# Attention with a top-k of each row in a 64-image vision tower: one left-over tile for two images, norm sums on ScalarE and GpSimd, scores on row halves, nine steps an image

### What is the reference?

```python
def tok(x, ln_gamma, ln_beta, W, b):          # x [64, 3, 224, 224]
    parts = [x] + [_shift2d(x, 8 * s[2], 8 * s[0]) for s in shifts]   # four diagonal shifts
    patches = ...                             # [B, 196, 3840], patches of 16 x 16 x 15
    mu, var = mean and variance of patches over the last axis
    xn = (patches - mu) * rsqrt(var + 1e-5) * ln_gamma + ln_beta
    return einsum('bnp,dp->bnd', xn, W) + b   # [B, 196, 192]

def attn(x, w_qkv, scale, w_out, b_out):      # 12 heads of 64
    q, k, v = heads of x @ w_qkv
    dots = einsum('bhid,bhjd->bhij', q, k) * scale[None, :, None, None]
    se = dots.mean(axis=1, keepdims=True)
    dots = where(diag, -inf, dots)
    keep = the top int(196 * 0.75) = 147 of each row of dots
    dots = where(keep, dots, -inf) + se
    out = einsum('bhij,bhjd->bhid', softmax(dots), v)
    return out.reshape(b, n, h * dh) @ w_out + b_out

def ffn(X, slot_params, scale, W_down, b_down, W_up, b_up):   # soft mixture: 8 experts x 4 slots
    Xn = l2_normalize(X, axis=-1)
    sp = l2_normalize(slot_params, axis=1) * scale
    logits = einsum('bmd,dnp->bmnp', Xn, sp)
    D = softmax(logits, axis=1); C = softmax over the 32 slots
    X_tilde = einsum('bmd,bmnp->bnpd', Xn, D)
    H = gelu(einsum('bnpd,ndh->bnph', X_tilde, W_down) + b_down)
    Y_tilde = einsum('bnph,nhd->bnpd', H, W_up) + b_up
    return einsum('bnpd,bmnp->bmd', Y_tilde, C)

h = tok(x, ...)
h = h + attn(layernorm(h), ...)
h = h + ffn(layernorm(h), ...)
```

### What was edited?

- Slots: an image has nine slots of two 128-row tiles. Two are of kind C01 (tokens 0 to 127 of one head to a tile) and one of kind C2 (tokens 128 to 191, two heads to a tile) for every four heads. The last 4 tokens of all heads of images b and b + 1, b even, form one tile, in rows 0 to 47 and 64 to 111, that VectorE takes with slot 8 of image b. VectorE has nine steps an image as before.
- Scores: the products of a head contract over 64 rows, each head from its own half of the partitions of q and k; the copy of q into a zero-padded layout by DMA (`qz`, 768 DMAs) is gone. The left-over tile is made of column halves.
- The head mean is made with the diagonal added once; one spread unit an image instead of two.
- Layer norm statistics: the sums come from ScalarE (`accum_out` of the copy, and of a Square with the negative mean as bias) and GpSimd, not from VectorE's bn_stats and bn_aggr.
- The slot block runs two images behind instead of one, the tokens two images ahead; the other engines have nine steps an image instead of ten. Rings of z, mn, rs, rv have six slots, v and qT two buffers, hb three. GpSimd's two long additions for the token statistics are cut into pieces of 56 rows.

```diff
--- before.py
+++ after.py
...
-DUOS = [None]
-for _pp in range(PAIRS // 2):
-    DUOS += [((2 * _pp, 0), (2 * _pp, 1)), ((2 * _pp + 1, 0), (2 * _pp + 1, 1)), ((2 * _pp, 2), (2 * _pp + 1, 2))]
-SLOTN = len(DUOS)
-TURNS = SLOTN - 1
+C01, C2, LEFT = "tokens 0 to 127", "tokens 128 to 191", "left-over tokens of two images"
+TURNS = 9
+LSLOT = TURNS
+KINDS = [C01, C01, C2] * 3 + [LEFT]
 RING = 4
-COPIED = [(0, 1), ()] + [(g,) for g in range(2, SLOTN)]
-UNITS = 14
-U_TX, U_QK, U_SE, U_SPREAD, U_V = 0, 1, 7, 8, 10
+ZRING = 6
+UNITS = 13
...
+def slot(b, g):
+    return (2 * TURNS + 1) * (b // 2) + (TURNS + 1) * (b % 2) + g
+def copied(b, g):
+    return slot(b, g) + 1
+def lagging(b, g, lag):
+    return (b, g - lag) if g >= lag else (b - 1, TURNS + g - lag)
...
+TOKEN_PLAN = {
+    0: {0: [(1, 0, 24)], 1: [(1, 24, 48)], 5: [(2, 0, 6)], 6: [(2, 6, 14)], 7: [(2, 14, 24)], 8: [(2, 24, 48)]},
+    "later": {2: [(2, 0, 10)], 3: [(2, 10, 14)], 4: [(2, 14, 22)], 5: [(2, 22, 28)], 6: [(2, 28, 31)], 7: [(2, 31, 41)], 8: [(2, 41, 48)]},
+}
...
-        z = [sb(f"z{i}", [128, 2, TOK]) for i in range(RING)]
-        mn = [sb(f"mn{i}", [128, 2]) for i in range(RING)]
-        rs = [sb(f"rs{i}", [128, 2]) for i in range(RING)]
-        rv = [sb(f"rv{i}", [128, 2]) for i in range(RING)]
-        pT = sb("pT", [TC, 2, HEADS, TOK])
+        z = [sb(f"z{i}", [128, 2, TOK]) for i in range(ZRING)]
+        mn = [sb(f"mn{i}", [128, 2]) for i in range(ZRING)]
+        rs = [sb(f"rs{i}", [128, 2]) for i in range(ZRING)]
+        rv = [sb(f"rv{i}", [128, 2]) for i in range(ZRING)]
+        pT = sb("pT", [TC, 2, HEADS, TOK + REST])
...
-        S = [ps(f"S{i}", [128, 512]) for i in range(2)]
+        S = ps("S", [128, 2, 512])
...
+            def spread_q(n):
                 sp.wait_ge(proj_out, n * UNITS + U_QK + PAIRS)
                 for s in range(2):
                     rows = slice(s * DH, (s + 1) * DH)
...
+                    sp.dma_start(ql[n % 2][rows, :].rearrange("p (a r) -> p a r", a=PAIRS)[:, :, s * REST:(s + 1) * REST],
+                                 qT[n % 2][rows, :, RC * DH:TOK]).then_inc(q_spread, 16)
...
+            def mean_scores(n):
+                bank, q, k = unit_bank(n, U_SE), qT[n % 2], kT[n % 2]
                 pe.wait_ge(proj_out, n * UNITS + U_QK + PAIRS)
...
+                for p in range(PAIRS):
+                    mm(bank[:, 0:TOK], q[:, p, 0:128], k[:, p, :], start=(p == 0), stop=False)
+                mm(bank[:, 0:TOK], id_mean[:], diag_b[:, 0, :], start=False, stop=True)
+                for p in range(PAIRS):
+                    last = mm(bank[0:TOK - 128, TOK:2 * TOK], q[:, p, 128:TOK], k[:, p, :],
+                              start=(p == 0), stop=(p == PAIRS - 1))
                 last.then_inc(proj_mm, 1)
...
+            def spread_mean(n):
+                bank = unit_bank(n, U_SPREAD)
                 pe.wait_ge(proj_out, n * UNITS + U_SE + 1)
...
+                r = DH * (n % 2)
+                for j, (lo, cols) in enumerate(((0, 128), (r, RESTALL))):
+                    o_ap = bank[lo:lo + cols, j * TOK:(j + 1) * TOK]
+                    mm(o_ap, dup[:, j, 0:cols], se_nat[:], start=True, stop=False)
+                    last = mm(o_ap, id_se[:, 0:cols], diag_b[:, 1 + j, :], start=False, stop=True)
                 last.then_inc(proj_mm, 1)
...
+            def scores01(b, g):
+                q, k = qT[b % 2], kT[b % 2]
+                if g:
+                    pe.wait_ge(x_copied, copied(b, g - 1))
+                elif b:
+                    pe.wait_ge(x_copied, copied(b - 1, TURNS - 1))
+                pe.wait_ge(proj_out, b * UNITS + U_QK + PAIRS)
+                for t in range(2):
+                    p, cols = 2 * (g // 3) + t, slice(t * TOK, (t + 1) * TOK)
+                    for s in range(2):
+                        rows = slice(s * DH, (s + 1) * DH)
+                        mm(S[:, s, cols], q[rows, p, 0:128], k[rows, p, :], start=True, stop=False)
+                    for s in range(2):
+                        last = mm(S[:, s, cols], id_b[:], diag_b[:, 0, :], start=False, stop=True)
+                        if t == 1:
+                            last.then_inc(scored, 1)
+            def scores2(b, g):
+                q, k = qT[b % 2], kT[b % 2]
+                pe.wait_ge(x_copied, copied(b, g - 1))
+                for t in range(2):
+                    p = 2 * (g // 3) + t
+                    for s in range(2):
+                        rows = slice(s * DH, (s + 1) * DH)
+                        mm(S[t * DH:(t + 1) * DH, s, 0:TOK], q[rows, p, 128:RC * DH], k[rows, p, :],
+                           start=True, stop=False)
+                for s in range(2):
+                    last = mm(S[:, s, 0:TOK], id_b[:], diag_b[:, 1, :], start=False, stop=True)
                 last.then_inc(scored, 1)
...
+            def scores_left(n):
+                bank = left_unit(n)
+                pe.wait_ge(proj_out, n * UNITS + U_SE + 1)
+                pe.wait_ge(q_spread, (n + 1) * 16 * QDMAS)
+                for p in range(PAIRS):
+                    for e in range(2):
+                        mm(bank[e * DH:(e + 1) * DH, 0:TOK], ql[e][:, p * DH:(p + 1) * DH], kT[e][:, p, :],
+                           start=(p == 0), stop=False)
+                mm(bank[:, 0:TOK], id_b[:], diag_b[:, 2, :], start=False, stop=True).then_inc(left_mm, 1)
+            def turn_probs(b, g):
+                if slot(b, g):
+                    pe.wait_ge(p_copied, slot(b, g))
+                pe.wait_ge(normed, copied(b, g))
                 gate(pe)
                 for jc in range(2):
...
+                    for j in range(tiles_of(g)):
+                        last = nc.tensor.transpose(PTB[0:TC, jc * 256 + j * 128:jc * 256 + (j + 1) * 128],
+                                                   z[slot(b, g) % ZRING][:, j, jc * TC:(jc + 1) * TC], idf[:])
                 last.then_inc(p_turned, 1)
...
+            def attend(b, pp):
+                if b or pp:
                     pe.wait_ge(av_out, b * 3 + pp)
...
+                pe.wait_ge(p_copied, copied(b, 3 * pp + 2) if b % 2 else copied(b, LSLOT))
...
+            def step(b, g):
+                n, m, f = b + 1, b - 1, b - 2
+                now, ahead, past, ffn = b < B, n < B, 0 <= m < B, 0 <= f < B
+                if now and g in (1, 4, 7):
+                    scores2(b, g + 1)
+                if now and g in (2, 5):
+                    scores01(b, g + 1)
+                if ahead and g == 8:
+                    scores01(n, 0)
+                if g == 0:
+                    if ffn:
+                        out_proj(f)
+                    if now:
+                        vv(b, 0)
+                        vv(b, 1)
+                if g == 1:
+                    if now:
+                        vv(b, 2)
+                        vv(b, 3)
+                    if past and m % 2:
+                        attend(m, 1)
+                if g == 2 and past:
+                    turn_probs(m, 8)
+                if g == 3:
+                    if ffn:
+                        turn_xf(f)
+                    if past:
+                        attend(m, 2 if m % 2 else 0)
+                    if ahead and b:
+                        turn_tokens(n)
+                    if ahead and b:
+                        qk(n, 0)
+                        qk(n, 1)
+                    if ffn:
+                        slot_logits(f)
+                if g == 4:
+                    if past and m % 2 == 0:
+                        attend(m, 1)
+                    if ahead and b == 0:
+                        turn_tokens(n)
+                    if ahead:
+                        for p in ((2, 3) if b else (0, 1)):
+                            qk(n, p)
+                if g == 5:
+                    if past and m % 2 == 0:
+                        attend(m, 2)
+                    if ahead:
+                        for p in ((4, 5) if b else (2, 3)):
+                            qk(n, p)
+                    if ffn:
+                        turn_cd(f)
+                if g == 6:
+                    if ffn:
+                        mix(f)
+                    if ahead and b:
+                        mean_scores(n)
+                    elif ahead:
+                        qk(n, 4)
+                        qk(n, 5)
+                    if ffn:
+                        down(f)
+                if g == 7:
+                    if ahead and b == 0:
+                        mean_scores(n)
+                    if now and b % 2:
+                        attend(b, 0)
+                if g == 8 and ffn:
+                    up(f)
+                for k, lo, hi in TOKEN_PLAN.get(b if b == 0 else "later", {}).get(g, ()):
+                    if b + k < B:
+                        tokens(b + k, lo, hi)
+                if ahead and g == (6 if b else 7):
+                    spread_mean(n)
+                if g == 7:
+                    if ahead and n % 2:
```

(143 more changed lines are left out.)

672 lines of the change are left out of this document (276 added, 396 removed).

### What did one profiled run look like?

How to read it: one execution, slowest core, us unless ns; L and a number is a source line. 1 busy time by engine, 2 the same in 40 slices (tenths; PEclk the granted TensorE clock), 3 DMA queues, 4 the chain that set the end, 5 groups by cost and what they waited for, 6 DMA issues and landing times.

```text
span 5047.1 us, 103003 instructions
## 1 busy us (share of the span) xinstructions
PE 4688.2 (93%) x28684; PEld 3950.2 (78%) x28684; DVE 4873.5 (97%) x25009; ACT 3028.8 (60%) x8460; POOL 2866.8 (57%) x4758
## 2 busy tenths in 40 slices
PE   5899999999999999999999999999999999999995
PEld 4787887887787888887888788878878878878873
DVE  2899999999999999999999999999999999999996
ACT  2466566566566566566566565665665665665653
POOL 2555655655655655655655555556555556556553
PEclk7999999999999999999999999999999999999996
DMA  3111111112112112112112112112211211211100
GB/s 81 24 29 24 27 28 25 27 24 29 27 22 31 27 22 31 27 23 30 27 23 30 27 23 29 28 23 29 29 23 27 30 22 27 31 23 27 29 16 3
DMA packets 322675, 136.39 MB, mean 27 GB/s; under 512 B 222383, under 2 KB 321621, under 8 KB 321877
## 3 DMA queue, kind: packets, MB, share of 16 engines
q1 hardware_dynamic: 322100, 129.80, 17.6%
HBM read 81.53 MB, written 9.63 MB: 18 GB/s over the span
## 4 chain that ended last, share of the span: by engine, by line
DVE 50%; PE 34%; issue 6%; POOL 5%; ACT 4%; SPq 0%; DMA 0%; POOLq 0%; DVEq 0%; ACTq 0%
DVE sc L1199 24%; DVE m L1194 21%; PE TOKB L345 11%; PE PROJ L378 3%; DVE z L1220 3%; PE AVB L456 3%; PE S L429 2%; PE PROJ L398 2%; PE PTB L441 2%; PE S L424 2%; PE PROJ L387 1%; PE PROJ L411 1%; ACT x_side L671 1%; PE TOKB L354 1%; DVE bn L1141 1%
## 5 line engine op out<-in xcount | busy, mean ns | idle before, releaser
L1199 DVE MATCH_REPLACE8 sc<-m,sc 128x196 f32<-128x196 f32 (+1 forms) x7296 | 2438.4, 337 | 0.0
L1194 DVE MAX8 m<-sc 128x8 f32<-128x196 f32 (+1 forms) x7296 | 2206.7, 341 | 48.3 <-ACT xs L728 48.3
L998 POOL TENSOR_TENSOR xs<-xs,se 128x392 f32<-128x392 f32 x576 | 586.5, 1018 | 1051.0 <-ACT xs L728 1051.0
L735 ACT ACTIVATE z<-z,mn 128x196 f32<-128x196 f32 (+1 forms) x1216 | 547.0, 455 | 443.9 <-DVE mn L1220 441.1
L345 PE MATMUL TOKB<-w_tok,x_side 128*98 128x193 f32 x3072 | 673.9, 373 | 0.0
L1005 POOL TENSOR_TENSOR rv<-rs,mone 128x2 f32<-128x2 f32 (+1 forms) x640 | 446.1, 697 | 396.3 <-ACT z L735 396.3
L345 PEld LDWEIGHTS TOKB<-w_tok,x_side 128*98 128x98 f32 x3072 | 649.5, 307 | 4.3
L378 PE MATMUL PROJ<-xnT,w_qkv 96*128 96x196 f32 x3072 | 604.4, 350 | 3.0 <-ACT xnT L698 0.8
L345 PE MATMUL TOKB<-w_tok,xw 128*98 128x193 f32 x3072 | 564.3, 337 | 29.4 <-DVE w_tok L1121 20.0
L1008 POOL TENSOR_SCALAR z<-z,rv 128x196 f32<-128x196 f32 (+1 forms) x1216 | 542.3, 457 | 63.6
L345 PEld LDWEIGHTS TOKB<-w_tok,xw 128*98 128x98 f32 x3072 | 538.2, 254 | 39.8 <-DVE w_tok L1121 20.3
(11 more groups left out here) (164 smaller groups left out, 7809.3 us busy)
## 6 DMA issues: line engine op xcount, KB each, us to landing
xw<-in_x SPq DMA_DIRECT2D x384, 182.0 KB
qz<-qT SPq DMA_DIRECT2D x768, 48.0 KB, 2.1
out_tokens<-o SPq DMA_DIRECT2D x64, 147.0 KB
xw<-in_x SPq DMA_DIRECT2D x384, 7.0 KB
w_tok<-in_wcorner SPq DMA_DIRECT2D x1, 2304.0 KB
ql<-qT SPq DMA_DIRECT2D x128, 6.0 KB, 1.9
w_qkv<-in_wqkv SPq DMA_DIRECT2D x1, 1728.0 KB
xq<-in_wcenter SPq DMA_DIRECT2D x1, 1152.0 KB
```

The lines of the kernel that those rows point to most:

```text
L735: last = A(z[i][0:rows, j, :], z[i][0:rows, j, :], ACT.Exp, bias=mn[i][0:rows, j:j + 1], scale=-1.0, accum_out=rs[i][0:rows, j:j + 1])
L998: ins = P.tensor_tensor(t[:], t[:], m_, ALU.add)
L1194: V.max(top[0:rows, t, :], t_sc[0:rows, j, :]).then_inc(steps, 1)
L1199: V.match_replace(out=t_sc[0:rows, j, :], in_to_replace=top[0:rows, t, :], in_values=t_sc[0:rows, j, :], imm_value=-BIG).then_inc(steps, 1)
```

### How fast was the old version?

| | before |
|---|---|
| time, median of 3 (lowest to highest) | 5055.97 us (5054.85 to 5057.74) |
| profiled execution, its own time / span | 5048.98 us / 5047.1 us |
| busy: PE, PEld | 4688.2 us (93%), 3950.2 us (78%) |
| busy: DVE, ACT, POOL | 4873.5 us (97%), 3028.8 us (60%), 2866.8 us (57%) |
| chain that ended last | DVE 50%, PE 34%, issue 6%, POOL 5%, ACT 4% |
| MAX8 and MATCH_REPLACE8 | 7296 of each, mean 341 and 337 ns |
| granted TensorE clock, mean | 0.968 of full speed |

### What was expected?

VectorE was taken to bound the kernel at 75.9 us an image; 3.5 us less, 224 us over 64 images, plus 20 us at the end took 5056 to 4852 us, 4848 with a shorter start; range 4805 to 4930 us.

### Faster or slower?

Change in run time: +4.1%.

| | before | changed |
|---|---|---|
| time, median (lowest to highest) | 5056.03 us (5054.85 to 5057.74), 4 runs | 5266.83 us (5259.81 to 5268.64), 4 runs |
| ratio to before | | 1.0414, 95% interval 1.0396 to 1.0432 |
| profiled execution, own time / span | 5048.98 / 5047.1 us | 5268.64 / 5266.6 us |
| first to last end step of VectorE (L1220, L1291) | 124.3 to 5001.8 us | 107.7 to 5198.6 us |
| after VectorE's last tile | 45 us | 68 us |

What follows compares the result with a forecast made beforehand.

Steps and rivals of the forecast that it cites:

- TensorE then stands at 68 or 72 us: just enough even then: TensorE's work an image: 68 us if row halves overlap, 72 us if not; it must keep up with 72.4 us.
- the 72.4 us an image that the forecast needed: Time an image that TensorE must keep up with; VectorE's 75.9 us was to fall by 3.5 us.
- its work falls by 3.5 us an image: VectorE, the bounding engine: 3.5 us less of 75.9 us an image, 224 us over 64 images.
- The left-over tile and the statistics: VectorE: two images share one left-over tile, 1.9 us an image saved; both norms' statistics leave it, 1.4 us.
- GpSimd's sums in pieces save VectorE 0.2 us: VectorE: cutting GpSimd's long sums into pieces may save another 0.2 us of blocked time an image, an estimate.
- The strongest way to slower: TensorE: halves don't overlap and it waits 4 us an image; 76.2 us an image, 5090 us; slower had chance 0.08.
- Row halves were to overlap and save 2.5 us: TensorE's other scores: about 2.5 us less an image if row halves overlap; otherwise six more half-height products add some 2 us.
- what was said of the left-over tile: TensorE's left-over scores on column halves: 24 passes for two images at 0.10 us, 1.2 us an image instead of 2.19.
- two slot blocks at the end cost 20 us: Kernel's end: two images' slot blocks, not one, follow VectorE's last tile, giving 20 us back, an estimate.
- 4 us had been allowed for: Kernel's start: somewhat shorter, so 4848 us was said instead of 4852 us.

### Why was the prediction wrong?

Main cause of the outcome: the new order of the steps lets TensorE run dry once an image. The chain that turns the token statistics of the next image into its normed, turned tokens goes over ScalarE and GpSimd twice, behind other work of both, and kept the changed kernel's chain of waits off TensorE for 21 us (2038.1 to 2059.2 us in the trace), longer than the independent products there last. From the scaled tokens to the first q and k it takes 20.7 us in the mean, where it took 11.1 us before. TensorE's idle time went from 3.7 to 6.9 us an image and its clock from 0.98 to 0.93; images took 79.7 us instead of 76.1. With nothing but the order of the work changed, so that the tokens were turned 10.5 us sooner after the output projection (17.9 instead of 28.4 us in the mean), the kernel took 4995.16 us instead of 5266.83 us, 1.1% faster than before the change, with 3.8 us of idle time an image. That kernel has every other part of the change in it, the row halves and the norm sums on ScalarE and GpSimd too, so none of them by itself can be what made the changed kernel slower than before.

From 1000 to 4000 us, in us an image:

| kernel | time | TensorE busy | TensorE idle | clock | VectorE busy |
|---|---|---|---|---|---|
| before | 76.1 | 72.5 | 3.7 | 0.98 | 75.8 |
| changed | 79.7 | 72.8 | 6.9 | 0.93 | 74.6 |
| changed, first norm sooner | 75.3 | 71.5 | 3.8 | 0.95 | 74.4 |
| changed, extra products | 80.3 | 75.4 | 4.9 | 0.97 | 74.9 |
| norm statistics back on VectorE | 83.3 | 76.4 | 6.9 | 0.88 | 75.5 |
| the same with extra products | 79.3 | 77.1 | 2.2 | 0.95 | 76.4 |

Step by step:

- "TensorE then stands at 68 or 72 us: just enough even then" is the step that failed. The busy time was guessed well, 72.8 us an image. But it was compared with the 72.4 us an image that the forecast needed as if TensorE never waited; its waits were a term of nothing, though the trace of before has 3.7 us of them an image (38 us of 785). Busy time says what an in-order engine does, not when it may do it; to 72.8 us came 6.9 us of waiting, and the sum is 79.7 us. Even with the waits as before it would have been 76.5 us. The growth of the waits could have been looked for in the diff. Before, ScalarE packed the image two ahead in steps 5 to 7, and the chain from the token statistics to the first q and k ran in steps 3 to 5; the change puts that chain into steps 0 to 3, and the packing, 7.2 us of it, into steps 1 and 2, on the engine that the chain goes over.
- That VectorE bounds the kernel and that its work falls by 3.5 us an image failed as well: its busy time fell by 1.2 us, from 75.8 to 74.6 us. The left-over tile and the statistics gave about what was said, 1.9 and 1.4 us (rounds over two tiles still repeat every 1.19 us). But the last operation of a tile, which has two SBUF inputs, got slower: all of them together took 429.5 us before and 538.2 us after, though there are 32 fewer, 1.7 us an image more. For the changed kernel VectorE's time did not count, since it holds 2% of the chain that ended last; but in the kernel with the first norm sooner VectorE is busy for 74.4 us of 75.3, so the 72.4 us an image behind the forecast were out of reach for it too.
- That GpSimd's sums in pieces save VectorE 0.2 us is a part of that, a figure that no row had shown, and its sign was wrong: from 1000 to 4000 us the last operations that overlapped the long sums took no longer than the 0.35 us of an undisturbed one before, and those that overlapped the pieces lost 9 us in all, 0.2 us an image. Most of the loss, 73 us against 24 us before, is with those that overlapped the head-mean addition, whose place against VectorE's work the new order moved. One took 2.00 us, against 0.35 us undisturbed, beside three operations of GpSimd in a row:

```profile
2095.88 0.42 POOL L1152 TENSOR_TENSOR hm<-hg,e_mask 96x64 f32<-96x64 f32 x1
...
2096.05 2.00 DVE L1291 CUSTOM_DVE_ANT_0 z<-sc,xs 128x196 f32<-128x196 f32 x1
2096.26 1.01 POOL L1105 TENSOR_TENSOR xs<-xs,se 128x392 f32<-128x392 f32 x1
2097.23 0.60 POOL L1102 TENSOR_TENSOR xs<-xs,se_left 128x196 f32<-128x196 f32 x1
```

The Trainium skill, "SBUF — State Buffer", section "Summary: rules for kernel authors", says that when VectorE has two SBUF inputs while GpSimd reads SBUF, the one that issues second is blocked until the first is done. The trace agrees that it is held up, and here it stayed so until the third of them was done (2097.83 us).
- The strongest way to slower, TensorE waiting 4 us an image on copies and GpSimd, 76.2 us an image and 5090 us in all, named the mechanism and gave it too small a chance and too small a size: its waits were 6.9 us, not 4, and its work was not 72 but 72.8 us, with part of it at half clock (12 passes of the output projection took 3.4 us or more in 26 of 37 images, and 2.12 us in every one before).
- Row halves were to overlap and save 2.5 us, or six more products to cost 2 us: neither came. The full slots' scores cost 7.2 us an image (three times 1.62 us for four tiles and 0.77 us for two), against 18 times 0.42 us, 7.6 us, before. Column halves did what was said of the left-over tile: 24 passes in 2.14 us for two images.
- That two slot blocks at the end cost 20 us held: 68 us behind VectorE's last tile instead of 45 us. The start was 17 us shorter, where 4 us had been allowed for.

Rivals that the runs bear on. VectorE waited 149 us in 3000 for GpSimd's head-mean addition, behind a block of sums; with the block divided that wait fell to 67 us and the time stayed (5261.65 us). The half clock: with extra products in the idle stretches the token products ran in 3.67 us instead of 6.44 us and the kernel took 5306.65 us, since the stretch was limited by the two other engines. The norm statistics on ScalarE and GpSimd: put back on VectorE the kernel took 5489.2 us, not less; TensorE waited no longer than in the changed kernel (6.9 us an image), but its q and k products ran at 1.2 GHz (5.56 us for 16 passes), and with extra products that kept TensorE at work it took 5261.84 us. So the new place of the statistics is not what cost. What it is worth by itself is not shown: undoing it cost 222 us without extra products, and with extra products in both kernels the undone one took 45 us less, and neither was run in the better order.

What stays open: of the 4.3 us an image that the reordering won, 3.0 us are idle time of TensorE and 1.3 us its busy time; how much came from the shorter way to the norm and how much from a better fill of the stretch (the tokens are turned ahead of the ten token products there, not behind them) was not separated. That filling counts is likely and not shown: with ScalarE's packing and ten token products moved out of the stretch the chain got 2 us shorter and the kernel took 5663.45 us, but the packing then held up later copies of q and k.

### What carries over to other kernels?

When two engines are both above 90%, a change that relieves one is worth only what the other can follow, and the other's busy time does not tell that: add the waits that it has already, and walk the chain that crosses engines once an image, in the new order, and compare its length with the independent work that the waiting engine has at that place. Look at every branch that must arrive before the wait ends; shortening one of two equal branches wins nothing and may move the idle time to where it hurts more. Work with a deadline (here the first norm of the next image) goes ahead of work without one on every engine that it passes.

### What did the runs show of the hardware?

- Extra work made a kernel 4% faster. With both norms' statistics on VectorE, TensorE waited 1.5, 1.1 and 1.8 us with 3.9 and 0.5 us of work between; in the third wait the granted clock fell to 1.2 GHz (0.75 in the mean from 2050 to 2052 us, 0.50 from 2052 to 2066 us). 21 useless products (42 passes) an image, put ahead of those waits, brought the clock from 0.88 to 0.95 and the time from 5489.2 to 5261.84 us. The Trainium skill, "TensorE: Matmul & The Clock Gate", section "What's actually happening", has it that the throttled state is the default and that activity releases it; the granted clock in these traces agrees. Where the slow products were not on the chain that sets the time, the same remedy cost 40 us.
- The clock fell to the lower level in the changed kernel without a long idle time, too: the first 12 passes of the output projection took 2.16 us in one image and 3.83 us in the next (granted clock 0.50 from 2108 to 2110 us), both behind a wait of 0.66 us.
- Two heads' score products on the two row halves (64 rows each, 128 columns) took 0.54 us for four passes, 0.135 us each, against 0.18 us for a pass over all 128 rows; on 64 x 64 quarters eight passes took 0.49 us, 0.061 us each. The Trainium skill, "TensorE: Matmul & The Clock Gate", section "The mechanism", says that products on different tiles of the array overlap almost wholly. Whole overlap would be 0.36 us in both cases (an estimate: two passes of 0.18 us one behind the other). The row halves, 0.54 us, and the quarters, 0.49 us, fell short of it, the halves with 128 columns most; two column halves came up to it (24 passes in 2.14 us, 0.089 us each).
